# Sharing out the quadrant copies of the first and the last four chunks anew, and loading the first inputs in thirds

## What was changed

The shares of the 16 quadrants become a function of the chunk. Chunk 0 was POOL 6, ACT 3, DVE 2, DMA 5; it becomes POOL 7, ACT 4, DVE 5, DMA 0. Chunks 92 to 94 were the same 6, 3, 2, 5 and become 5, 2, 2, 7. Chunk 95 becomes 5, 3, 3, 5. All other chunks stay at POOL 8, ACT 2, DMA 6. The first 1536 columns of inputs_t, one DMA of 768 KB before, are loaded by three DMAs of 256 KB with a semaphore each, with xt's load issued after the first of them, and each of the first three key groups waits for its own third.

```diff
--- before.py
+++ after.py
@@ -52,22 +52,29 @@
     assert GROUPS * UNITS == STEPS and ALL_GROUPS == ALL_STEPS
 
 
-    POOL_MOVES = ((0, 0), (1, 1), (2, 2), (3, 3), (0, 1), (1, 2), (2, 3), (3, 0))
-    ACT_MOVES = ((1, 0), (3, 2))
-    DMA_MOVES = ((0, 2), (2, 0), (1, 3), (3, 1), (0, 3), (2, 1))
-    HELPED = [k for k in range(ALL_CHUNKS) if k == 0 or k >= ALL_CHUNKS - CHUNKS]
+
+    QUADRANTS = ((0, 0), (1, 1), (2, 2), (3, 3), (0, 1), (1, 2), (2, 3), (3, 0),
+                 (1, 0), (3, 2), (0, 2), (2, 0), (1, 3), (3, 1), (0, 3), (2, 1))
+    HELPED = [0, *range(ALL_CHUNKS - CHUNKS, ALL_CHUNKS)]
+
+    def shares(k):
+        if k == 0:
+            return 7, 4, 5
+        if k == ALL_CHUNKS - 1:
+            return 5, 3, 3
+        return (5, 2, 2) if k in HELPED else (8, 2, 0)
 
     def by_pool(k):
-        return POOL_MOVES[:6] if k in HELPED else POOL_MOVES
+        return QUADRANTS[: shares(k)[0]]
 
     def by_act(k):
-        return ACT_MOVES + POOL_MOVES[6:7] if k in HELPED else ACT_MOVES
+        return QUADRANTS[shares(k)[0] : sum(shares(k)[:2])]
 
     def by_dve(k):
-        return POOL_MOVES[7:] + DMA_MOVES[5:] if k in HELPED else ()
+        return QUADRANTS[sum(shares(k)[:2]) : sum(shares(k))]
 
     def by_dma(k):
-        return DMA_MOVES[:5] if k in HELPED else DMA_MOVES
+        return QUADRANTS[sum(shares(k)) :]
 
     def moves_landed(k):
         return 16 * sum(len(by_dma(j)) for j in range(k % TURNED, k + 1, TURNED))
@@ -117,6 +124,7 @@
         inputs = ring[:, SLOTS - 2 :, :, :].bitcast(F32).rearrange("p s a n -> p (s a n)")
 
         weight_landed = sem("weight_landed")
+        first_inputs_landed = [sem(f"first_inputs_landed{h}") for h in range(GROUPS)]
         inputs_landed = [sem(f"inputs_landed{c}") for c in range(CHUNKS)]
         values_landed = [sem(f"values_landed{i}") for i in range(CHUNKS)]
         first_adj_landed = [sem(f"first_adj_landed{s}") for s in range(SLOTS)]
@@ -190,7 +198,8 @@
 
             def load_adj(k):
                 j = k - SLOTS
-                sp.wait_ge(moved[j % TURNED], moves_landed(j))
+                if by_dma(j):
+                    sp.wait_ge(moved[j % TURNED], moves_landed(j))
                 sp.wait_ge(act_moved, j + 1)
                 sp.wait_ge(pool_moved, j + 1)
                 if j in HELPED:
@@ -211,8 +220,11 @@
                 sp.dma_start(rows_of(out, p), out_sb[:, p % 2, :, :]).then_inc(out_stored[p % 2], 16)
 
             sp.dma_start(weight_sb[:, :], weight_t).then_inc(weight_landed, 16)
-            load_inputs(0)
-            load_xt(0)
+            for h in range(GROUPS):
+                hs = slice(h * GROUP, (h + 1) * GROUP)
+                sp.dma_start(inputs[:, hs], inputs_t[:, hs]).then_inc(first_inputs_landed[h], 16)
+                if h == 0:
+                    load_xt(0)
             load_first_adj(0)
             load_inputs(1)
             load_first_adj(1)
@@ -251,7 +263,9 @@
         @block.tensor
         def _(pe):
             def make_keys(h):
-                if h % GROUPS == 0:
+                if h < GROUPS:
+                    pe.wait_ge(first_inputs_landed[h], 16)
+                elif h % GROUPS == 0:
                     pe.wait_ge(inputs_landed[h // GROUPS], 16)
                 if h >= 2:
                     pe.wait_ge(keys_ready, h - 1)
@@ -285,7 +299,8 @@
                 if q == 0 and p >= 2:
                     pe.wait_ge(y_ready, p - 1)
                 if j == 0:
-                    pe.wait_ge(moved[k % TURNED], moves_landed(k))
+                    if by_dma(k):
+                        pe.wait_ge(moved[k % TURNED], moves_landed(k))
                     pe.wait_ge(pool_moved, k + 1)
                     pe.wait_ge(act_moved, k + 1)
                     if k < CHUNKS:
```

## What the kernel has to compute

```
anchor_adj = einsum('md,de,ne->mn', x, weight, input)        # 6144 x 6144, d = e = 128
scores     = where(adj > 0, anchor_adj, -2**32 + 1)
atten      = softmax(scores / 0.07, axis=1)
y          = x + atten @ input
out        = (y - mean(y)) / sqrt(var(y) + 1e-5)             # by row
```

## Baseline

| what | value |
|---|---|
| time, median of 3 runs (lowest to highest) | 951.3 us (950.98 to 951.74) |
| profiled execution: its time, its span | 951.05 us, 949.2 us |
| busy share PE, DVE, ACT, POOL | 97%, 78%, 79%, 72% |
| PE in the chain that ended last | 94% |
| PE idle ahead of the values' matmuls (L297), all of the span | 10.6 us |
| DMA rate in the first 40th of the span | 364 GB/s |
| one quadrant's copy: POOL, ACT, DVE | 0.82 us median, 0.84 us, 0.55 us median (0.55 to 1.09) |
| DMA copy: issue on SP's queue, then issue to landing | 0.6 us, 2.1 to 12.3 us (2.2 median) |
| four matmuls of a step (L297) in steady state, three of scores | 0.86 us, 0.69 us |

### Profiler output for the unedited kernel

How to read it: one execution, slowest core, us unless ns; L and a number is a source line. 1 busy time by engine, 2 the same in 40 slices (tenths; PEclk the granted TensorE clock), 3 DMA queues, 4 the chain that set the end, 5 groups by cost and what they waited for, 6 DMA issues and landing times.

```text
span 949.2 us, 12481 instructions
## 1 busy us (share of the span) xinstructions
PE 920.5 (97%) x4104; PEld 771.9 (81%) x4104; DVE 744.4 (78%) x910; ACT 752.5 (79%) x786; POOL 684.9 (72%) x878
## 2 busy tenths in 40 slices
PE   7869999999999999999999999999999999999986
PEld 4558888888888888888888888888888888888875
DVE  4867788878877888788788778887887788878874
ACT  4786797797977977978879779779797797797872
POOL 0575867876878678768777786787687867876775
PEclk9989999999999999999999999999999999999999
DMA  9995776877778768768777787687777777876632
GB/s 364 320 258 184 241 259 207 270 223 255 224 250 255 236 209 277 237 229 247 236 255 234 231 256 257 210 269 220 259 223 249 253 237 213 272 238 224 216 78 53
DMA packets 91536, 223.76 MB, mean 236 GB/s; under 512 B 13584, under 2 KB 65616, under 8 KB 91472
## 3 DMA queue, kind: packets, MB, share of 16 engines
q1 hardware_dynamic: 90448, 219.83, 72.1%
q0 software_dynamic: 1024, 3.15, 1.4%
HBM read 163.64 MB, written 3.15 MB: 176 GB/s over the span
## 4 chain that ended last, share of the span: by engine, by line
PE 94%; DMA 2%; DVE 1%; issue 1%; SPq 1%; ACT 0%; POOLq 0%; DVEq 0%; POOL 0%
PE sum_ps L297 51%; PE score_ps L278 14%; PE score_ps L276 14%; PE score_ps L277 14%; DMA cols_of<-ring 2%; PE sum_ps L258 1%; PE sum_ps L304 1%; DVE ring L389 1%; SPq L207 1%; DVE ring L404 1%; DMA ring<-inputs_t_dram 0%; ACT ring L349 0%; ACT cols_of L358 0%; DVE exp_bias L399 0%; POOLq L75 0%
## 5 line engine op out<-in xcount | busy, mean ns | idle before, releaser
L525 POOL COPY cols_of<-ring 32x768 f32<-32x768 f32 x758 | 625.4, 825 | 217.3 <-DVE ring L404 186.0
L297 PE MATMUL sum_ps<-cols_of,values_sb 128*128 128x256 f32 x2304 | 587.1, 379 | 10.6 <-DMA cols_of<-ring 5.8
L297 PEld LDWEIGHTS sum_ps<-cols_of,values_sb 128*128 128x128 f32 x2304 | 435.3, 189 | 92.0 <-issue 6.3
L349 ACT ACTIVATE ring<-ring,exp_bias 128x1536 f32<-128x1536 f32 x192 | 301.7, 1572 | 154.1 <-DVE exp_bias L399 151.7
L404 DVE STREAM_TRANSPOSE ring<-ring 128x1536 f32<-128x1536 f32 x192 | 339.7, 1769 | 83.0 <-ACT ring L349 82.8
L389 DVE CUSTOM_DVE_ANT_0 ring<-score_ps,ring 128x1536 f32<-128x1536 f32 x192 | 333.4, 1736 | 46.1 <-PE score_ps L278 46.0
L276 PE MATMUL score_ps<-keys_hi,query_hi 128*128 128x512 f32 x576 | 328.7, 571 | 6.1 <-DVE unit_max L389 6.1
L342 ACT ACTIVATE ring<-ring 128x1536 f32<-128x1536 int32 x192 | 282.4, 1472 | 6.3 <-DMA ring<-adj_dram 6.3
L278 PE MATMUL score_ps<-keys_hi,query_lo 128*128 128x512 f32 x576 | 228.1, 396 | 0.0
L277 PE MATMUL score_ps<-keys_lo,query_hi 128*128 128x512 f32 x576 | 226.4, 393 | 0.0
L358 ACT ACTIVATE cols_of<-ring 32x768 f32<-32x768 f32 x197 | 165.9, 842 | 6.5 <-DVE ring L404 3.1
(11 more groups left out here) (24 smaller groups left out, 123.1 us busy)
## 6 DMA issues: line engine op xcount, KB each, us to landing
ring<-adj_dram SPq DMA_DIRECT2D x178, 768.0 KB, 5.8
cols_of<-ring SPq DMA_DIRECT2D x571, 96.0 KB, 2.2
ring<-adj_dram SPq DMA_DIRECT2D x7, 1536.0 KB, 18.2
ring<-inputs_t_dram SPq DMA_DIRECT2D x4, 768.0 KB, 11.4
xt_sb<-x_t_dram SPq DMA_DIRECT2D x24, 128.0 KB, 5.9
values_sb<-values_dram POOLq DMA_DIRECT2D x16, 192.0 KB, 16.2
x_sb<-x_dram SPq DMA_DIRECT2D x24, 128.0 KB, 6.1
out_dram<-out_sb SPq DMA_DIRECT2D x24, 128.0 KB, 6.1
```

The costliest lines, as they stand in the source:

```text
L297: last = pe.matmul(sum_ps[p % 2][:, 0, :], values_sb[:, k % CHUNKS, b, :], probs, start=q == 0 and b == 0, stop=q == STEPS - 1 and b == BL ...
L349: nc.scalar.activation(unit(g), unit(g), ACT.Exp, bias=exp_bias[:, p % 3, t : t + 1], scale=SCALE, accum_out=unit_sum[:, p % 3, t, c : c + ...
L525: last = nc.gpsimd.tensor_copy(turned(k, a, c), quadrant(k, a, c))
```

## Expected

PE does not wait from 60 to 900 us, so gains lie at both ends: 5.0 us for an earlier first sum, 1.0 from the slow stretch and 1.4 at the end make 7.4 us, so 943.9 us, range 940.5 to 947.

## Timing with the edit

Change in run time: -0.46%.

| | before | after |
|---|---|---|
| time, median of 5 runs | 951.5 us (950.98 to 951.98) | 947.34 us (946.51 to 947.93) |
| profiled execution: time, span | 951.05 us, 949.2 us | 947.93 us, 946.1 us |

The change makes the kernel faster by 4.2 us: the ratio of the times is 0.9954, with a 95% interval of 0.994 to 0.9969. That is the forecast direction, at a little over half the forecast size of 7.4 us, and 0.3 us above the forecast range. The profiled execution of the changed kernel is the longest of its five, so its trace accounts for 3.1 us.

The account below looks back on a forecast made before the run.

Parts of the forecast that it names:

- loading the first inputs in thirds: At the start: a third of the load leaves 512 KB out of PE's 5.99 us wait, an estimated 1.4 us.
- the DMA copies of chunk 0 gone: At 53.9 us: PE's 5.82 us wait for chunk 0's DMA copies goes; POOL's seven copies end well before.
- three more copies on DVE: Ahead of the masking that PE's last scores need: the price is 1.7 to 3.3, say 2.2 us.
- 1 us of slow matmuls given back: First four matmuls after the wait, 2.08 us against 0.86 in steady state: a shorter wait returns about 1 us.
- 1.4 us won in the tail: Last products: POOL ends earlier, DMA sets the start near 936.4 instead of 937.37; ACT's missing copy brings half a microsecond.
- loads ahead of them in the queue: At 53.9 us: chunk 0's DMA copies, which PE awaits for 5.82 us, sit in the queue behind the loads.
- the strongest way to the other side: DVE's five copies all take 1.09 us, PE's clock falls, seven issues of 0.6 us delay tail chunks: about 953.5 us.

## Afterwards

### Why the time fell by 4.2 us and not by 7.4

The forecast was a sum of four terms: loading the first inputs in thirds, 1.4 us won; the DMA copies of chunk 0 gone, 5.8 us of PE's wait won and 2.2 us lost again to three more copies on DVE; 1 us of slow matmuls given back; 1.4 us won in the tail. The first had the wrong sign; in the profile the price of the DVE copies and the gain from the slow matmuls were each 1.1 us larger than forecast, and these two cancel.

**The main cause of the gain: chunk 0 no longer waits for DMA.** The kernel before let PE stand for 5.82 us ahead of its first product (the first matmuls with the values, which need all 16 copies of chunk 0), since chunk 0's DMA copies landed up to 12.3 us after their issue. The forecast put that down to loads ahead of them in the queue; in the trace, from 40 to 60 us, the loads of the values on POOL's own queue took 53% of the DMA engines' time and SP's queue 50%. No run moved those loads. With those copies on POOL and ACT, DVE keeping its two, and the first inputs loaded whole, the kernel took 942.6 us, against 950.83 for the kernel before beside it. PE's third product then starts at 58.13 us instead of 65.18: 7.05 us, close to the forecast 5.8 and 1.0. So this step was right. The row of the kernel before:

```profile
65.18 1.02 PE L297 MATMUL sum_ps<-cols_of,values_sb 128*128 128x256 f32 x4
```

The changed kernel gives back about half of the 8.2 us, in two places.

**The step that failed: the thirds were put down as 1.4 us won, and they cost about 1.5 us.** The kernel before with only the three loads took 952.45 us instead of 950.83 (ratio 1.002, 1.0011 to 1.003). With two copies on DVE, the thirds took 944.0 us and the whole load 942.6. The changed kernel with the load whole again took 945.61 instead of 947.34, in another set of runs, in which the kernel before was 0.7 us faster too. The forecast took 512 KB off the first wait at an unchanged rate, and let the start of 4.27 instead of 5.99 us carry through. PE did start 1.72 us earlier. But the loads behind went slower. The windows view of the changed kernel (length, busy time and count of PE, weight loads, DVE, ACT and POOL, granted clock, DMA share, GB/s):

```profile
4.00:6.00 2.00, 1.73 (x2) 0.57 (x3) 0.00 (x0) 0.00 (x0) 1.27 (x3) 1.00 0.75 246
6.00:8.00 2.00, 2.00 (x4) 0.56 (x3) 0.69 (x1) 0.60 (x1) 0.38 (x3) 1.00 1.06 311
8.00:10.00 2.00, 2.00 (x4) 0.96 (x4) 0.69 (x1) 0.60 (x2) 0.00 (x0) 1.00 0.84 298
```

The same stretches of the kernel with the first inputs whole and all else as changed:

```profile
4.00:6.00 2.00, 0.00 (x0) 0.00 (x0) 0.00 (x0) 0.00 (x0) 0.00 (x0) 1.00 1.02 404
6.00:8.00 2.00, 1.89 (x3) 0.89 (x4) 0.00 (x0) 0.00 (x0) 1.37 (x4) 1.00 1.02 421
8.00:10.00 2.00, 2.00 (x4) 0.72 (x3) 0.69 (x1) 0.70 (x2) 0.28 (x3) 1.00 1.02 406
```

At 246, 311 and 298 GB/s instead of 404, 421 and 406, over 2 us each, the loads fall behind by 2 x (158 + 110 + 108) = 752 KB, which is 1.9 us at 400 GB/s. The first adj and the second and third inputs (each 1536 columns of inputs_t) then come too late. ACT waits for the adj:

```profile
12.73 1.48 ACT L357 ACTIVATE ring<-ring 128x1536 f32<-128x1536 int32 x1 [2.14 <-DMA ring<-adj_dram]
```

PE waits for the inputs, 2.31 us up to 14.65 and 0.74 us up to 20.30 us, which the kernel before did not do; the chain that ends at the bias runs through the second of these waits. The bias of the row maximum, which every exponential needs, comes at 40.33 us instead of 37.53 (the kernel before first):

```profile
37.53 0.30 DVE L399 TENSOR_SCALAR exp_bias<-row_max 128x2 f32<-128x2 f32 x1
...
40.33 0.29 DVE L414 TENSOR_SCALAR exp_bias<-row_max 128x2 f32<-128x2 f32 x1
```

In all five traces with thirds the rate at 4 to 6 us was 224 to 246 GB/s, in all three with the whole load 391 to 404. With the big load of adj issued ahead of the second and third thirds the rate was still 224 GB/s and the time 949.42 us, so it is not the later issue of that load. Nor are the thirds' rows of 2 KB in each partition, instead of 6, what makes most of it: a packet of 2 KB took 84 ns (median) and one of 6 KB 234 ns, by which 16 busy DMA engines would move about 390 and 420 GB/s (an estimate from these times), and in the run with the big load ahead the thirds moved at 423 GB/s. The DMA share at 4 to 6 us was 0.66 to 0.80 with thirds and 1.01 to 1.02 without, so for a part of that stretch the engines stood idle, behind a first load that was done sooner; at 6 to 8 us they were busy (1.06) at 311 GB/s, with single packets of up to 1.7 us. What they waited for stays open. The Trainium skill ("DMA: Bandwidth & Descriptors", Bandwidth) tells to batch loads to 1 MiB or more for 75% of peak; the direction agrees with the 246 against 404 GB/s here, though the page's figures are for loads issued from GpSimd and these overlap on one queue of SP.

**A term too small: three more copies on DVE cost 2.9 to 3.3 us and not 2.2.** The forecast had 1.7 to 3.3 us for them and took the lower half; by its own row, two copies in 1.65 us, it would have been 2.5. What it named as the strongest way to the other side, five copies at nearly the contended price and a fall of PE's clock in the longer wait, is what came, without the delay of the tail. The tile's view of the changed kernel while chunk 0 is copied (duration in ns, least, median, most):

```profile
L540 POOL COPY cols_of<-ring x7: 820/1055/1196, 47.5 to 54.0; 32x768 f32<-32x768 f32 x7
L426 DVE COPY cols_of<-ring x5: 547/1084/1090, 47.5 to 51.4; 32x768 f32<-32x768 f32 x5
```

The shortest DVE copy took 0.55 us; beside POOL's copies the median is 1.08, and POOL's median too rises from the 0.82 us of the kernel before to 1.06. The five took 4.94 us where two had taken 1.65. They stand in DVE's order ahead of the masking that frees the score buffer, so PE waited 6.11 us for DVE and its clock fell: granted 0.50, the 1.2 GHz level, from 54 to 57.5 us. With two copies on DVE and ten on POOL the third product started at 60.05 instead of 63.37 us, 20.1 us behind the bias instead of 23.0: 2.9 us. The times say the same: 942.6 us with two copies on DVE against 945.61 with five, the first inputs whole in both. POOL's seven copies were never what PE waited for; its ten cost PE about 0.1 us. The Trainium skill ("SBUF — State Buffer", Who interferes with whom) says that a VectorE instruction in a 2-port mode, which a copy can enter, and a GpSimd instruction exclude one another on a shared pair of ports; the trace agrees in that both copies grow when they run together, 0.55 to 1.08 us and 0.82 to 1.06.

**The slow stretch: right in kind, larger than said.** In the kernel before the granted clock was 0.50 from 59.7 to 64 us, over the first products; after the change the slow stretch lies in the scores ahead of them, and from 60 us the clock is 1.00. The windows of the two (sixth figure behind the length: the clock):

```profile
59.70:64.00 4.30, 4.26 (x10) 3.45 (x11) 0.88 (x1) 2.00 (x3) 3.84 (x6) 0.50 0.79 245
...
54.00:57.50 3.50, 3.19 (x8) 2.51 (x9) 3.50 (x4) 3.50 (x5) 0.82 (x2) 0.50 0.74 169
```

The first product starts 0.33 us later than before, the third 1.81 us earlier, so this gave 2.1 us where 1 was forecast. The head won only these 1.8 us in the profiled execution.

**The tail: right in size, by another way.** From the start of PE's last 60 products in one piece to the end of its products took 39.8 us before (902.98 to 942.8) and 38.6 after (901.18 to 939.74): 1.3 us, forecast 1.4. With only the tail's shares put back the kernel took 949.11 us, 1.8 us more than the changed kernel. The forecast had the last chunk's products start earlier by a shorter wait. In the trace PE no longer waits ahead of any of the last three chunks, which together with the closer run of its products gives 3.1 us (80 products in 17.43 us instead of 20.50). Of this, 1.7 us go again in the 16 products ahead of them, where the granted clock was 0.50 from 918 to 921 us, and 0.1 us in the wait for chunk 92, now for its DMA copies. The kernel before:

```profile
918.55 3.69 PE L297 MATMUL sum_ps<-cols_of,values_sb 128*128 128x256 f32 x16 [2.46 <-issue]
```

That this sum comes to nearly the forecast 1.4 us is in part luck: neither the 3.1 nor the 1.7 us stood in the forecast.

Together: in the profiled executions the account closes. The bias 2.8 us late instead of 1.4 early makes 4.2 us, DVE 1.1 more, the clock 1.1 the other way, the tail 0.1: 4.3 us, which is what the 3.1 us between the two profiles are short of 7.4. From the bias to the third product the kernel before took 27.65 us and the changed kernel 23.04, so chunk 0's part gave 4.6 us, just what the forecast had for it (5.8 and 1.0 less 2.2); that was luck, two errors of 1.1 us against one another. The shortfall is that of the thirds. The median of the runs is better than this trace by 1.1 us; with thirds in the order of the change the bias came 1.9 to 2.8 us later than without in the traces, so how late the loads come differs from execution to execution.

### What to carry to other kernels

A wait that is taken away by moving work to other engines is worth its length less what that work delays on the engine that takes it: read in program order what stands behind the new work, and price a copy by its duration beside the engine that it will run next to (1.08 us here, not 0.55). When a first load is cut up so that an engine can start earlier, ask which later load binds next: here PE began 1.72 us earlier in the changed kernel, and the loads behind came so late that the cut alone made the kernel before 1.6 us slower. A start that is no earlier can still be a gain if the matmuls behind it run at the full clock, so compare the third product and not the first.

### What the runs showed of the hardware that was not expected

- Three loads of 256 KB instead of one of 768 KB, with the same bytes behind them, took the DMA from 391 to 404 GB/s down to 224 to 246 at 4 to 6 us, in every trace, and a large load issued between them did not bring it back: its own packets then moved at 224 GB/s. The smaller packets explain little of it (medians of 84 ns for 2 KB, 234 ns for 6 KB; 423 GB/s with both under way at 10 to 12 us).
- PE's granted clock fell to 0.50 after a wait of only 2.11 us at 11.5 us in the kernel with the thirds alone, while in the changed kernel it stayed at 1.00 after 2.31 us at the same place of the program. In the tail it fell after 2.57 us and stayed at 1.00 after 2.46 us. So by these traces the length of a wait of 2 to 3 us did not say whether the clock would fall.
